# Two FFNs whose down projection yields token tiles, with a new order of a chunk's work

### What is the reference?

```python
def _L0_attn_a_ref(x, Wqkv, Wo, bo):
    ...
    return out @ Wo + bo
def _L0_attn_b_ref(x, Wq, Wk, Wv, Wo, bo, rel_pos_bias):
    ...
    return out @ Wo + bo
def _L0_ffn_ref(x, w_gate, w_up, w_down):
    wg = _dequant(w_gate, x.dtype)
    wu = _dequant(w_up, x.dtype)
    wd = _dequant(w_down, x.dtype)
    gate = jnp.einsum('bsd,hd->bsh', x, wg)
    up = jnp.einsum('bsd,hd->bsh', x, wu)
    h = jax.nn.silu(gate) * up
    return jnp.einsum('bsh,dh->bsd', h, wd)
x = L0_attn_a_x
x = x + _L0_attn_a_ref(_layernorm(x, axis=-1), L0_attn_a_Wqkv, L0_attn_a_Wo, L0_attn_a_bo)
x = x + _L0_ffn_ref(_layernorm(x, axis=-1), L0_ffn_w_gate, L0_ffn_w_up, L0_ffn_w_down)
x = x + _L0_attn_b_ref(_layernorm(x, axis=-1), ..., L0_attn_b_bo, L0_attn_b_rel_pos_bias)
x = x + _L0_ffn_ref(_layernorm(x, axis=-1), L0_ffn_w_gate, L0_ffn_w_up, L0_ffn_w_down)
return x
```

### What does the change do?

In both FFNs the down projection now takes 128 tokens of h as the stationary operand and the down weights as the moving one, so y comes out with tokens on partitions. VectorE adds it from PSUM to the stream; the copy by ScalarE and the transposes of y are gone. The order within a chunk changes on all four engines: VectorE starts with the end of chunk n-1 and the addition for chunk n+1, TensorE transposes the attention's result two chunks ahead and forms down(n) after the transposes of chunk n-1's normalized result. That normalization moves from VectorE to GpSimd. Some PSUM banks are named anew, in the second attention too.

```diff
--- before.py
+++ after.py
@@ -926,8 +926,8 @@
     f.att, f.xb, f.xc, f.x2, f.xn, f.xnT = att, tiles(xb), [tiles(xc0), tiles(xc1)], tiles(x2), tiles(xn), xnT
     if not second:
         f.attT, f.xe = more[0], tiles(more[1])
-    gate, h, y = cut(hidden_room, (2 * CH, NH * CH, CH))
-    f.gate, f.h, f.y = gate.rearrange("p (j t) -> p j t", j=2), h.rearrange("p (j t) -> p j t", j=NH), y
+    gate, h = cut(hidden_room, (2 * CH, NH * CH))
+    f.gate, f.h = gate.rearrange("p (j t) -> p j t", j=2), h.rearrange("p (j t) -> p j t", j=NH)
     small = [cut(stats[:, k, :], (TPC * 6, TPC * 2, TPC, TPC)) for k in range(2)]
     (f.stat, f.mv, f.ve, f.rstd), (f.stat2, f.mv2, f.ve2, f.rstd2) = [
         (st.rearrange("p (t s) -> p t s", t=TPC), mv.rearrange("p (t s) -> p t s", t=TPC), ve, rstd) for st, mv, ve, rstd in small]
@@ -938,7 +938,7 @@
         sem("xc_ready"), sem("f_stats"), sem("f_aggr"), sem("f_var"), sem("f_rstd"), sem("f_xn"))
     f.xn_T, f.xnT_ready, f.gate_mm, f.up_mm, f.silu_done, f.h_ready = (
         sem("f_xn_T"), sem("f_xnT"), sem("gate_mm"), sem("up_mm"), sem("silu_done"), sem("h_ready"))
-    f.y_mm, f.y_ready, f.y_T, f.x2_ready, f.x_kept = sem("y_mm"), sem("y_ready"), sem("y_T"), sem("x2_ready"), sem("x_kept")
+    f.y_mm, f.x2_ready, f.x_kept = sem("y_mm"), sem("x2_ready"), sem("x_kept")
     f.stats2_done, f.aggr2_done, f.var2_ready, f.rstd2_ready, f.xe_ready, f.xe_T, f.xeT_ready = (
         sem("e_stats"), sem("e_aggr"), sem("e_var"), sem("e_rstd"), sem("e_xn"), sem("e_T"), sem("e_xnT"))
     bank = lambda n: g.ps[:, n * CH:(n + 1) * CH]
@@ -1087,14 +1087,24 @@
             pool.wait_ge(f.var2_ready, n + 1)
             pool.tensor_tensor(f.rstd2[:, :], f.ve2[:, :], g.expo[:, 0:TPC], ALU.pow).then_inc(f.rstd2_ready, 1)
 
+        def end_normal(n):
+            pool.wait_ge(f.rstd2_ready, n + 1)
+            if not known(n, 1):
+                pool.wait_ge(f.xe_T, n)
+            for t in range(TPC):
+                ins = pool.tensor_scalar(f.xe[:, t, :], f.x2[:, t, :], f.mv2[:, t, 0:1], f.rstd2[:, t:t + 1], ALU.subtract, ALU.mult)
+            ins.then_inc(f.xe_ready, 1)
+
         def body(n, i):
-            if not is_last(n):
-                with_bias(n + 1)
             if not second and not known(n, 1):
                 end_rstd_of(n - 1)
+                end_normal(n - 1)
             if not is_last(n):
                 rstd_of(n + 1)
-
+            if n + 2 < NC:
+                with_bias(n + 2)
+
+        with_bias(1)
         run(body)(pool)
 
     @block.scalar
@@ -1112,7 +1122,7 @@
 
         def end_back(n):
             act.wait_ge(f.xe_T, n + 1)
-            act.copy(g.xnT[:, ds(n * CH, CH)], f.psA).then_inc(f.xeT_ready, 1)
+            act.copy(g.xnT[:, ds(n * CH, CH)], f.psF).then_inc(f.xeT_ready, 1)
 
         def silu(n, j):
             act.wait_ge(f.gate_mm, n * NH + (j + 1))
@@ -1121,17 +1131,14 @@
             act.activation(f.gate[:, j % 2, :], f.psG[j % 2], ACT.Silu).then_inc(f.silu_done, 1)
 
         def body(n, i):
-            silu(n, 0)
             if not is_last(n):
                 att_back(n + 1)
-            silu(n, 1)
-            silu(n, 2)
-            act.wait_ge(f.y_mm, n + 1)
-            act.copy(f.y[:, :], f.psY).then_inc(f.y_ready, 1)
+            for j in range(NH):
+                silu(n, j)
+            if not second and not known(n, 1):
+                end_back(n - 1)
             if not is_last(n):
                 normal_back(n + 1)
-            if not second and not known(n, 1):
-                end_back(n - 1)
 
         run(body)(act)
 
@@ -1183,37 +1190,29 @@
 
         def end(n, i):
 
-            dve.wait_ge(f.y_T, n + 1)
+            dve.wait_ge(f.y_mm, n + 1)
             if not known(n, 1):
                 dve.wait_ge(f.x_kept, n * 16)
                 if not second:
                     dve.wait_ge(f.xe_ready, n)
-            dve.tensor_tensor(f.x2[:, :, :], f.tiles(f.psF), f.xc[i][:, :, :], ALU.add).then_inc(f.x2_ready, 1)
+            dve.tensor_tensor(f.x2[:, :, :], f.tiles(f.psY), f.xc[i][:, :, :], ALU.add).then_inc(f.x2_ready, 1)
             if not second:
                 dve.wait_ge(f.x2_ready, n + 1)
                 stats(f.x2, f.stat2, f.stats2_done)
                 variance(n, f.stat2, f.mv2, f.ve2, f.stats2_done, f.aggr2_done, f.var2_ready)
 
-        def end_normal(n):
-            dve.wait_ge(f.rstd2_ready, n + 1)
-            if not known(n, 1):
-                dve.wait_ge(f.xe_T, n)
-            norm(f.xe, f.x2, f.mv2, f.rstd2, f.xe_ready)
-
         def body(n, i):
-            hidden(n, 0)
             if not known(n, 1):
                 end(n - 1, 1 - i)
             if not is_last(n):
                 middle(n + 1, 1 - i)
-            hidden(n, 1)
+            hidden(n, 0)
             if not is_last(n):
                 middle_variance(n + 1)
+            hidden(n, 1)
             hidden(n, 2)
             if not is_last(n):
                 normal(n + 1, 1 - i)
-            if not second and not known(n, 1):
-                end_normal(n - 1)
 
         run(body)(dve)
         end(NC - 1, 1)
@@ -1222,10 +1221,7 @@
     def _(pe):
         def att_transposed(n):
             pe.wait_ge(f.att_loaded, (n + 1) * 16)
-            if not known(n, 1):
-                pe.wait_ge(f.xc_ready, n)
-                if not second and not known(n, 2):
-                    pe.wait_ge(f.silu_done, n * NH - (NH - 1))
+            pe.wait_ge(f.xc_ready, n)
             for t in range(TPC):
                 ins = pe.transpose(f.psA[:, t * P:(t + 1) * P], f.att[:, t * P:(t + 1) * P], g.identf[:, :])
             ins.then_inc(f.att_T, 1)
@@ -1247,23 +1243,26 @@
                 ins = pe.transpose(f.psT[:, t * P:(t + 1) * P], f.xn[:, t, :], g.identf[:, :])
             ins.then_inc(f.xn_T, 1)
 
-        def end_transposed(n, middles):
+        def end_transposed(n):
 
             pe.wait_ge(f.xe_ready, n + 1)
-            pe.wait_ge(f.xc_ready, middles)
             if not known(n, 1):
                 pe.wait_ge(f.xeT_ready, n)
             for t in range(TPC):
-                ins = pe.transpose(f.psA[:, t * P:(t + 1) * P], f.xe[:, t, :], g.identf[:, :])
+                ins = pe.transpose(f.psF[:, t * P:(t + 1) * P], f.xe[:, t, :], g.identf[:, :])
             ins.then_inc(f.xe_T, 1)
 
-        def y_transposed(n):
-            pe.wait_ge(f.y_ready, n + 1)
+        def down(n):
+
             if not known(n, 1):
                 pe.wait_ge(f.x2_ready, n)
             for t in range(TPC):
-                ins = pe.transpose(f.psF[:, t * P:(t + 1) * P], f.y[:, t * P:(t + 1) * P], g.identf[:, :])
-            ins.then_inc(f.y_T, 1)
+                for j in range(NH):
+                    if t == 0:
+                        pe.wait_ge(f.h_ready, n * NH + (j + 1))
+                    ins = pe.matmul(f.psY[:, t * P:(t + 1) * P], f.h[:, j, t * P:(t + 1) * P], g.wdT[:, j * P:(j + 1) * P],
+                                    start=j == 0, stop=j == NH - 1)
+            ins.then_inc(f.y_mm, 1)
 
         def gate_and_up(n, j, between=lambda: None):
             if not (known(n, 1) and j < 2):
@@ -1276,30 +1275,19 @@
 
         def body(n, i):
             pe.wait_ge(f.xnT_ready, n + 1)
-            gate_and_up(n, 0)
-            if not known(n, 1):
-                y_transposed(n - 1)
-            if not second and not is_last(n):
-                att_transposed(n + 1)
-            gate_and_up(n, 1, lambda: None if is_last(n) else projected(n + 1))
+            gate_and_up(n, 0, lambda: None if is_last(n) else projected(n + 1))
+            gate_and_up(n, 1)
             gate_and_up(n, 2)
-            if not known(n, 1):
-                pe.wait_ge(f.y_ready, n)
-            for j in range(NH):
-                pe.wait_ge(f.h_ready, n * NH + (j + 1))
-                ins = pe.matmul(f.psY, g.wdT[:, j * P:(j + 1) * P], f.h[:, j, :], start=j == 0, stop=j == NH - 1)
-            ins.then_inc(f.y_mm, 1)
+            if not second and not known(n, 1):
+                end_transposed(n - 1)
+            down(n)
             if not is_last(n):
                 normal_transposed(n + 1)
-            if second and not (isinstance(n, int) and n + 2 >= NC):
+            if n + 2 < NC:
                 att_transposed(n + 2)
-            if not second and not known(n, 1):
-                end_transposed(n - 1, NC if is_last(n) else n + 2)
-
-        if second:
-            att_transposed(1)
+
+        att_transposed(1)
         run(body)(pe)
-        y_transposed(NC - 1)
 
 
 
@@ -1404,8 +1392,8 @@
         t_done, pv_done, o_out = sem("b_transposed"), sem("b_pv"), sem("b_o_out")
         act_out, dve_out = sem("b_ring_out_act"), sem("b_ring_out_dve")
         psS = [g.ps[:, 0:T], g.ps[:, T:2 * T]]
-        psR = [g.ps[:, 2 * T + k * CH:2 * T + (k + 1) * CH] for k in range(3)]
-        psO = g.ps[:, 3 * T + CH:4 * T]
+        psR = [g.ps[:, k * CH:(k + 1) * CH] for k in (4, 5, 7)]
+        psO = g.ps[:, 3 * T:3 * T + CH]
         psY = [psR[2], psO]
```

(2 more changed lines are left out.)

### What did one profiled run look like?

One profiled execution on the slowest core, in us unless ns is written; L12 is line 12 of the kernel. 1 busy time (PEld: TensorE's weight loads), 2 busy tenths in 40 slices (PEclk: granted clock), 3 DMA queues, 4 the chain that ended last, 5 costly groups with the idle time before them and its releaser, 6 DMA issues. The chain is left out here.

```text
span 1827.4 us, 35195 instructions
## 1 busy us (share of the span) xinstructions
PE 1737.2 (95%) x11897; PEld 941.2 (52%) x11897; DVE 1235.7 (68%) x3009; ACT 1112.9 (61%) x2607; POOL 612.8 (34%) x955
## 2 busy tenths in 40 slices
PE   6799999999988899999999999999999999999888
PEld 3333333333334456666666666666666666666543
DVE  6888888888637666666666666666666666666564
ACT  5448888888863366566566566566566666666422
POOL 6613332333332233333333333333333333333311
PEclk9779999999999999999999999999999999999999
DMA  4501111111101100000000000000000000000011
GB/s 126 159 2 46 42 37 39 46 45 34 31 28 43 43 11 13 24 13 13 24 13 13 24 13 13 24 13 12 25 12 13 24 13 13 24 13 13 20 41 41
DMA packets 57152, 54.62 MB, mean 30 GB/s; under 512 B 7570, under 2 KB 50354, under 8 KB 56982
## 3 DMA queue, kind: packets, MB, share of 16 engines
q1 hardware_dynamic: 56566, 51.18, 9.7%
q10 hardware_dynamic: 416, 1.25, 0.2%
HBM read 36.84 MB, written 11.56 MB: 26 GB/s over the span
## 5 line engine op out<-in xcount | busy, mean ns | idle before, releaser
L1542 POOL TENSOR_SCALAR room<-room,b_rden 128x256 f32<-128x256 f32 (+7 forms) x512 | 374.9, 745 | 721.4 <-DVE b_rden L1630 721.4
L1576 ACT ACTIVATE room<-room,b_neg_max 128x256 f32<-128x256 f32 (+7 forms) x512 | 393.9, 772 | 246.9 <-DVE b_neg_max L1623 246.9
L1623 DVE CUSTOM_DVE_ANT_0 room<-ps,band 128x256 f32<-128x256 f32 (+7 forms) x512 | 359.9, 754 | 151.3 <-PE ps L1731 106.0
L734 DVE TENSOR_REDUCE row_max<-ps 128x1 f32<-128x512 f32 (+2 forms) x576 | 357.5, 683 | 48.0 <-PE ps L794 45.6
L696 ACT ACTIVATE probs<-ps 128x512 f32<-128x512 f32 (+3 forms) x768 | 317.1, 508 | 54.3 <-PE ps L816 46.5
L1740 PE MATMUL ps<-identf,room 128*128 128x128 f32 x2304 | 316.1, 280 | 11.4 <-ACT pair_qk L1566 1.8
L1740 PEld LDWEIGHTS ps<-identf,room 128*128 128x128 f32 x2304 | 252.8, 141 | 108.8 <-issue 56.5
L1731 PE MATMUL ps<-pair_qk 64*128 64x512 f32 (+3 forms) x1536 | 292.6, 506 | 2.8 <-DVE b_neg_max L1623 2.8
L1640 DVE COPY probsT<-ps 128x256 f32<-128x256 f32 (+2 forms) x256 | 137.0, 540 | 106.1 <-PE ps L1740 106.1
L794 PE MATMUL ps<-stack 64*128 64x128 bf16 (+2 forms) x1280 | 179.0, 274 | 8.3 <-issue 6.8
L1731 PEld LDWEIGHTS ps<-pair_qk 64*128 64x128 f32 x1536 | 130.2, 187 | 100.9 <-issue 87.6
(11 more groups left out here) (181 smaller groups left out, 1932.6 us busy)
## 6 DMA issues: line engine op xcount, KB each, us to landing
band<-bias_rows_dram SPq DMA_DIRECT2D x64, 128.0 KB, 2.1
stack<-qk_parts_dram SPq DMA_DIRECT2D x64, 96.0 KB
qk_parts_dram<-room SPq DMA_DIRECT2D x6, 768.0 KB, 4.7
stack<-qk_parts_dram SPq DMA_DIRECT2D x64, 64.0 KB
bias_rows_dram<-bias_rows_once_dram SPq DMA_DIRECT2D x16, 192.0 KB, 3.7
w_pair<-L_attn_b_Wq SPq DMA_DIRECT2D x33, 64.0 KB, 1.9
w_pair<-L_attn_b_Wk SPq DMA_DIRECT2D x33, 64.0 KB, 2.0
w_pair<-L_attn_b_Wv SPq DMA_DIRECT2D x33, 64.0 KB, 1.9
```

The costliest lines, as they stand in the source:

```text
L734: dve.reduce_max(dst, src, AX.X).then_inc(p1_max, 1)
L1542: pool.tensor_scalar(p, p, rden[:, slot, k, h:h + 1], 1.0, ALU.mult, ALU.mult).then_inc(norm_done, 1)
L1576: act.activation(p, p, ACT.Exp, bias=mneg[:, slot, k, h:h + 1], scale=-1.0, accum_out=den[:, slot, k, h:h + 1]).then_inc(exp_done, 1)
L1623: dve.tensor_tensor_reduce(out=sc[slot][:, h, lo:lo + w], in0=psS[h][:, lo:lo + w], in1=band[par][:, h, T - w:T], scale=1.0, scalar=-LOW, ...
```

### How long did it take before?

| what | value |
|---|---|
| median of 3 runs | 1828.19 us (1828.1 to 1830.68) |
| the profiled execution: own time, span | 1829.18 us, 1827.4 us |
| TensorE matmul busy | 1737.2 us (95%) |
| VectorE, ScalarE, GpSimd busy | 1235.7 us (68%), 1112.9 us (61%), 612.8 us (34%) |
| first FFN: first and last gate product start | 527.9 us, 616.4 us |
| first FFN: first gate product of one chunk to that of the next | 12.26 us (563.98 to 576.24) |
| second FFN: first and last gate product start | 1740.8 us, 1818.6 us |
| second FFN: first gate product of one chunk to that of the next | 10.75 us (1772.13 to 1782.88) |

### Did it help?

The kernel now needs 0.87% less time.

The kernel after took 1813.16 us (median of 4 runs, 1812.8 to 1814.62), the kernel before 1829.43 us beside it: a ratio of 0.9913, 95% interval 0.990 to 0.9926. The prediction was 1810.5 us, range 1804 to 1820 us. The profiled execution's span fell from 1827.4 to 1811.0 us.

A forecast was written before the change was run, and what follows sets the result against it. Both FFNs were taken as bounded by TensorE plus one wait per chunk. About 6 us (second FFN), 10 us (first) and 1.2 us per tail sum to 18 us less, 1810 us; predicted 1810.5 us, range 1804 to 1820 us.

The forecast's parts named there:

- TensorE's own work hardly changes: Both FFNs, per chunk: y transposes go, -0.43 us; 24 down products of about 2.9 us replace about 2.57 us, +0.34 us.
- The row behind the forecast: Trace row before the change: eight 128-column products took 0.97 us, so 24 down products take about 2.9 us.
- The forecast of the periods: Time per chunk: second FFN 9.9 instead of 10.75 us, first FFN about 10.8 instead of 12.26 us.
- The wait for the last hidden tile: Second FFN: down needs that tile in its first token tile, stalls some 0.5 us and ends near 8.5 us.
- the number of periods: Period gains counted over seven periods: about 6 us in the second FFN; the first FFN's gain was about 10 us.
- The tails: End of each FFN: each loses a copy and transposes, about 1.2 us each.
- the normalized tile of the second FFN: Rstd ready early, only the last hidden tile (near 6.1 us) holds the normalization; normalized tile ready near 8.2 us.
- the move of one normalization from VectorE to GpSimd: First FFN: VectorE's second normalization goes to GpSimd and overlaps; part of the period falling from 12.26 to about 10.8 us.
- The prediction's strongest way to slower: First FFN: GpSimd's normalization takes several us, not about 2, delaying rstd; chunks wait 2 us more, 1838 us; slower: 0.03.

### Why was the prediction right?

**The main cause.** In each chunk of the kernel before, TensorE ended its down products and stood idle for VectorE: 0.99 us for the next chunk's normalized tile in the second FFN, and in the first 1.01 us for that tile and 0.37 us for the old chunk's normalized result. The new order of the lists makes both before TensorE asks for them. With the new order and the old down projection (copy and transposes of y kept) the kernel took 1813.6 us, ratio 0.9912 (0.9896 to 0.9929) to before; the whole change took 1813.16 us, ratio 0.9913 (0.990 to 0.9926); the new down projection in the old order took 1827.7 us, ratio 0.9997 (0.9988 to 1.0007). The gain is the order's.

**That TensorE's own work hardly changes was right.** The 24 products of 128 columns took 2.91 us in the first FFN, where 2.9 had been forecast, and they replace 2.57 us of products and 0.43 us of transposes. The row behind the forecast, 0.97 us for eight, is that of the eight weight loads; the products themselves, from the start of their row (567.43) to that of the next product (568.40), took 0.97 us too.

**The forecast of the periods was right.** 9.9 us had been forecast for the second FFN and 9.87 was measured; 10.8 for the first, and 10.77 was measured. The wait for the last hidden tile had been put at 0.5 us and was 0.41 us in the second FFN; the down products were to end 8.5 us after the gate product and ended 8.6 us after it. VectorE's part in this is shown by a kernel that differs from the change in one thing, that VectorE forms the first hidden tile ahead of the two additions again: the second FFN's period went back to 10.76 us, and the whole took 1859.66 us, most of it by waits in the first FFN. The moves in TensorE's list were not timed one by one, so which of them the gain needs stays open; two moves on GpSimd were, and made no difference (below).

**The term that was mis-sized is the number of periods.** The prediction took the gain of one period seven times in each FFN, 7 x 0.85 and 7 x 1.46 us, and got 6 and 10 us; the stretches from the first chunk's gate to the last one's shrank by 4.02 and 8.81 us. The one period that had been read from the trace before stood for the middle ones; the first and the last were shorter already (9.85 and 9.81 us beside 10.75; 11.44 and 11.33 beside 12.27), so that five periods had the whole gain to give, not seven. The first period of the second FFN even grew, to 10.14 us. The tails, from the last chunk's gate to the first product of the attention or to the last addition, gave 2.31 us and 1.00 us where 1.2 each had been forecast. The 2.31 us need both halves of the change: that tail took 11.11 us before, 10.78 with the new down projection alone, 11.29 with the new order alone and 8.80 with both. In sum the gain was 16.4 us in the profiled executions instead of 18.

**A reason was missing.** Before, VectorE's normalization ran beside GpSimd's bias addition and took 2.06 us instead of 1.12. The prediction reckoned with some 2.1 us for it in the new order too, and had the normalized tile of the second FFN ready 8.2 us after the gate product; the change moved the addition away, and the tile was ready after 7.2 us. This step was off without harm, since the down products end later. In the old order the same overlap decides: with the addition kept off the normalization and nothing else changed, the second FFN had a period of 9.82 us, its seven periods took 67.95 us (73.43 before, 69.41 with the change), and the kernel took 1822.67 us. So in the second FFN one added wait brings what the reordering brings. The first FFN gained nothing by it (12.31 us), since the addition only moved from the first of two normalizations to the second. The change doesn't depend on it: with the addition forced onto the normalization in the new order the kernel took 1813.17 us.

**What was counted as help and is none.** The prediction named the move of one normalization from VectorE to GpSimd as part of the first FFN's gain. With it put back on VectorE, ahead of the second hidden tile, the kernel took 1813.6 us, no difference. GpSimd took 3.13 us for it, not the 2 us estimated, which cost nothing as long as it started early; in the kernel with VectorE's first hidden tile ahead of the additions it started late, and TensorE waited 3.96 us for it. The prediction's strongest way to slower, a kernel held back by this very wait, was therefore a real mechanism that the order of the change avoids.

### What carries over to other kernels?

When the fullest engine stands idle once per tile, follow the chain that makes its next operand and put that chain's links ahead of work that nobody awaits yet; here that gave 15 us, while taking a copy and four transposes per tile out gave nothing by itself. Look first at what runs beside the last link of that chain: here one added wait gave 6 us. Before multiplying a gain per tile, read the first and the last tile too: an odd one out (here the last chunk, 0.94 us shorter) also shows what the others wait for. Two changes that come together should be timed apart, in the old order and in the new.

### What did the hardware show?

Four tensor_scalar instructions of VectorE (128x128 float32, SBUF to SBUF) took 1.12 us alone and 2.06 us when one GpSimd addition of 1.27 to 1.30 us ran beside them, both where the addition started first, by 0.06 us, and where it started 0.16 us after them. Of eight in a row, four paid (3.08 and 3.13 us in all). VectorE's products that read up from PSUM took 0.67 and 0.68 us and its statistics 0.87 us also beside GpSimd's 3.13 us normalization, no more than without it; one tensor_scalar of 128x4 took 0.27 us there instead of 0.17. The Trainium skill, page "SBUF — State Buffer", section "SBUF: two separate sides", says that a pair of ports is shared by VectorE and GpSimd and that one instruction holds it whole while the other is blocked, where VectorE's instruction is in a mode with two ports or has two inputs in SBUF. The trace fits that for tensor_scalar (2.06 against 1.12 us) and for the products with one input in PSUM; that these tensor_scalar instructions ran in such a mode is not shown by any run here.

The same normalization of four 128x128 tiles took 3.13 us on GpSimd and 1.12 us on VectorE. And TensorE's granted clock fell within a chunk of the kernel with VectorE's first hidden tile first: it was 1.00, TensorE then stood idle for 3.96 us, and the stretches around and behind that wait had 0.58 and 0.54 of full speed, near the 1.2 GHz level. 24 products of 128 columns then took 4.84 us instead of 3.08, and the clock was at 1.00 again in the stretch behind them.
